# Second attention: where the keyed steps of each unit stand among the turns

**Profile.** How to read it: one execution, slowest core, us unless ns; L and a number is a source line. 1 busy time by engine, 2 the same in 40 slices (tenths; PEclk the granted TensorE clock), 3 DMA queues, 4 the chain that set the end, 5 groups by cost and what they waited for, 6 DMA issues and landing times. The chain is left out here.

```text
span 1792.6 us, 40238 instructions
## 1 busy us (share of the span) xinstructions
PE 1586.3 (88%) x14992; PEld 1183.4 (66%) x14992; DVE 1014.5 (57%) x2173; ACT 1075.5 (60%) x2636; POOL 522.3 (29%) x947
## 2 busy tenths in 40 slices
PE   2899999999999999998499977888899999959886
PEld 2788888888888888886377764343333333238775
DVE  5555566556555555564354535677788887024442
ACT  2766777767766776674443331267777878634332
POOL 2233233333232333331542210132234111034332
PEclk9899999999999999999699986599999999559998
DMA  6100001000100000000502427012200000000000
GB/s 224 45 5 4 4 10 40 5 3 10 43 5 3 4 13 5 1 3 4 171 1 95 147 88 256 8 32 60 61 20 2 1 2 2 1 10 1 13 13 24
DMA packets 47484, 64.47 MB, mean 36 GB/s; under 512 B 6208, under 2 KB 29152, under 8 KB 46816
## 3 DMA queue, kind: packets, MB, share of 16 engines
q1 hardware_dynamic: 39648, 51.20, 8.5%
q10 hardware_dynamic: 7680, 11.14, 2.0%
HBM read 41.08 MB, written 20.99 MB: 35 GB/s over the span
## 5 line engine op out<-in xcount | busy, mean ns | idle before, releaser
L1894 ACT ACTIVATE att_probs<-att_keyed_ps 128x512 f32<-128x512 f32 (+3 forms) x640 | 306.7, 532 | 143.0 <-PE att_keyed_ps L1802 129.4
L1903 DVE TENSOR_REDUCE att_maxima<-att_rows_ps 128x2 f32<-128x1024 f32 (+3 forms) x320 | 334.4, 1063 | 77.2 <-PE att_rows_ps L1787 41.3
L1821 PE MATMUL att_out_ps<-att_probs,values_v_ones 128*32 128x256 f32 (+1 forms) x2304 | 194.6, 413 | 4.7 <-ACT att_out_t L1877 4.3
L534 POOL TENSOR_TENSOR mem_v_rest<-mem_v,mem_beta_rest 128x512 f32<-128x512 f32 x64 | 82.1, 1284 | 303.7 <-DVE mem_probs L917 286.0
L559 POOL TENSOR_TENSOR mem_weighted_memory<-mem_from_memory,mem_beta 128x512 f32<-128x512 f32 x64 | 81.8, 1277 | 235.2 <-ACT mem_from_memory L776 235.2
L900 DVE TENSOR_TENSOR mem_memory<-mem_memory,mem_rows_ps 128x258 f32<-128x258 f32 x120 | 45.4, 420 | 144.5 <-PE mem_rows_ps L653 144.5
L828 ACT ACTIVATE mem_probs_t<-mem_turn_ps 128x256 f32<-128x256 f32 x64 | 24.5, 383 | 156.9 <-PE mem_turn_ps L722 156.9
L1821 PEld LDWEIGHTS att_out_ps<-att_probs,values_v_ones 128*32 128x32 f32 x2304 | 48.1, 113 | 82.1 <-ACT att_probs L1894 46.7
L896 DVE TENSOR_TENSOR mem_memory<-mem_memory,mem_rows_ps 128x516 f32<-128x516 f32 x64 | 44.3, 692 | 92.5 <-PE mem_rows_ps L653 92.5
L653 PE MATMUL mem_rows_ps<-mem_neg_delta,mem_sigma_k 64*128 64x129 f32 x1024 | 91.6, 297 | 3.2 <-DVE mem_att L924 1.9
L591 PE MATMUL mem_proj_ps<-mem_v_hi,mem_keyed_hi 128*128 128x256 f32 x256 | 77.7, 303 | 10.9 <-DVE mem_sigma L869 7.5
(11 more groups left out here) (294 smaller groups left out, 4694.5 us busy)
## 6 DMA issues: line engine op xcount, KB each, us to landing
q_parts<-front_parts SPq DMA_DIRECT2D x24, 256.0 KB
stacks_k_rest<-k_parts SPq DMA_DIRECT2D x24, 256.0 KB, 9.1
k_parts<-front_parts SPq DMA_DIRECT2D x18, 256.0 KB
stacks_q_odd<-q_parts ACTq DMA_DIRECT2D x16, 256.0 KB, 5.1
in_x<-L_attn_x SPq DMA_DIRECT2D x4, 512.0 KB, 5.6
raw_k<-L_attn_Wk SPq DMA_DIRECT2D x4, 512.0 KB, 4.7
raw_q<-L_attn_Wq SPq DMA_DIRECT2D x4, 512.0 KB, 5.5
raw_v<-L_attn_Wv SPq DMA_DIRECT2D x4, 512.0 KB, 6.7
```

What stands on the lines that cost most here:

```text
L534: pool.tensor_tensor(v_rest[b][:, p], v[b][:, p], beta_rest[:], ALU.mult).then_inc(v_rest_ready.sem, 1)
L1821: last = pe.matmul(out_ps[2 * HD * i:2 * HD * (i + 1), low:high], v_ones.weights(kb, side * PAIRS1 + 2 * g + hp), probs[:, s % 3, hp, side ...
L1894: act.activation(probs[:, s % 3, i // SIDES, i % SIDES, off:CHUNK], keyed_ps[:, (G * s + i) % 3, off:CHUNK], ACT.Exp, scale=HD ** -0.5).th ...
L1903: dve.reduce_max(maxima[:, :, hp, r, kc], rows_ps[:, place_of["rows", 2 * t + hp] % 2, :, 0:width], AX_X).then_inc(rows_read, 1)
```

**Old kernel.**

| what | before |
|---|---|
| median of 3 runs | 1791.42 us |
| profiled execution, own time | 1794.3 us |
| its span | 1792.6 us |
| TensorE busy | 1586.3 us (88%) |
| ScalarE busy | 1075.5 us (60%) |
| VectorE busy | 1014.5 us (57%) |
| exponentials of the keyed steps (L1894) | 640, 306.7 us busy |
| maxima of the row scores (L1903) | 320, 334.4 us busy |
| first row scores of the second attention | start at 1094.2 us |
| keyed scores (L1802) | 1139.3 to 1574.3 us |
| granted clock, mean of the execution | 0.931 |

**Reference program.**

```python
def _L1_attn_ref(x, w_qkv, b_qkv, w_out, b_out):
    H, Hd = 16, 16
    qkv = jnp.einsum('bsd,ed->bse', x, w_qkv) + b_qkv
    ...
    scores = jnp.einsum('bhqd,bhkd->bhqk', q, k) / math.sqrt(Hd)
    scores = scores + causal[None, None]
    attn = jax.nn.softmax(scores, axis=-1)
    out = jnp.einsum('bhqk,bhkd->bhqd', attn, v)
    out = jnp.transpose(out, (0, 2, 1, 3)).reshape(B, S, D)
    return jnp.einsum('bsd,ed->bse', out, w_out) + b_out
```

**Patch.** The fixed `LEAD` of 20 turns goes. Keyed step s now stands in turn `turn_of[s]`: at the earliest five turns after the last row step of its own unit, and at the earliest one turn after the keyed step ahead of it. All engines follow the same table, in which `step_at` gives the keyed step of a turn.

```diff
-        LEAD = R * CHUNKS + 4
-        TURNS = STEPS + LEAD + 5
...
+        AFTER_MAX = 5
+        turn_of = []
+        for s, (c, g, kb) in enumerate(E_STEPS):
+            at_maxima = min(e for e in ends if e >= s) + AFTER_MAX
+            turn_of.append(max(at_maxima, turn_of[-1] + 1 if turn_of else 0))
+        step_at = {t: s for s, t in enumerate(turn_of)}
+        TURNS = turn_of[-1] + 6
+
+        def ended(t):
+
+            return ends.index(step_at[t]) if step_at.get(t) in ends else None
+
         def out_unit(t):
-            return ends.index(t - LEAD - 4) if t - LEAD - 4 in ends else None
+            return ended(t - 4)
...
-                pool.wait_ge(exped, G * (centre_turns[i] - LEAD))
+                pool.wait_ge(exped, G * sum(t < centre_turns[i] for t in turn_of))
...
-            free_turns = [t for t in range(ends_of_chunk[1] + LEAD + 5, STEPS) if all(not e - 2 <= t <= e + 3 for e in ends)]
+            free_turns = [t for t in range(turn_of[ends_of_chunk[1]] + 5, STEPS) if all(not e - 2 <= t <= e + 3 for e in ends)]
...
-            work = [(s + LEAD, 1, mask_step, s) for s in diagonals]
+            work = [(turn_of[s], 1, mask_step, s) for s in diagonals]
             work += [(ends[k] + 1, 0, split_max, k) for k in range(len(ends))]
-            work += [(ends[k] + LEAD + 5, 2, divide, k) for k in range(len(ends))]
+            work += [(turn_of[ends[k]] + 5, 2, divide, k) for k in range(len(ends))]
...
             for t in range(TURNS):
-                e = t - LEAD
+                e, weighed = step_at.get(t, -1), step_at.get(t - 2, -1)
                 if out_unit(t) is not None:
                     turn_out(out_unit(t))
                 key_scores(e, 0)
                 row_scores(t, 0)
-                weigh(e - 2, 0)
+                weigh(weighed, 0)
                 key_scores(e, 1)
                 row_scores(t, 1)
                 if max_unit(t) is not None:
                     turn_max(max_unit(t))
-                weigh(e - 2, 1)
+                weigh(weighed, 1)
...
-            for s in range(STEPS + 5):
-                if s - 3 in ends:
-                    k = ends.index(s - 3)
-                    act.wait_ge(weighted, s - 2)
+            for t in range(TURNS):
+                if ended(t - 3) is not None:
+                    k = ended(t - 3)
+                    act.wait_ge(weighted, ends[k] + 1)
...
-                if s < STEPS:
+                if t in step_at:
+                    s = step_at[t]
```

More of the change, by code:

```diff
@@ L1870, in load_raw @@
                     act.dma_start(tile[:, at, :], source[:, at, :]).then_inc(raw_loaded, 16)
-            for s in range(STEPS + 5):
-                if s - 3 in ends:
-                    k = ends.index(s - 3)
-                    act.wait_ge(weighted, s - 2)
+            for t in range(TURNS):
+                if ended(t - 3) is not None:
+                    k = ended(t - 3)
+                    act.wait_ge(weighted, ends[k] + 1)
                     reach(act, out_turned, k)
                     act.activation(out_t[:], out_ps[:], ACT.Copy).then_inc(out_copied, 1)
-                if s - 4 in ends:
-                    k = ends.index(s - 4)
+                if ended(t - 4) is not None:
+                    k = ended(t - 4)
                     act.wait_ge(out_turned, k + 1)
@@ L1931, in _ @@
                     copy_max(max_unit(t))
-                if t - LEAD - 5 in ends:
-                    invert_sums(ends.index(t - LEAD - 5))
+                if ended(t - 5) is not None:
+                    invert_sums(ended(t - 5))
 def phase_back(nc, core, att, raw, gate_scale, up_scale, w_out, b_out, out):
```

**After the run.** New time over old: 1.0106, so slower.

| what | before | after |
|---|---|---|
| median | 1791.56 us (5 runs, 1780.54 to 1792.85) | 1818.61 us (5 runs, 1806.02 to 1836.83) |
| ratio after to before, 95% interval | | 1.0106 (1.0061 to 1.0152) |
| profiled execution, its span | 1792.6 us | 1832.8 us |
| granted clock, mean of that execution | 0.931 | 0.906 |

The kernel became slower.

A forecast was written before the change was run, and what follows sets the result against it. The prediction took TensorE as the limit wherever row scores and keyed steps share a turn. From 1791 us it added 10 for the start, took off 1 for later gaps and added 7 for the clock: 1807 us, within 1790 to 1830.

The forecast's parts named there:

- a pause at the start: At the first keyed step, turn 8, TensorE waits for unit 0's maxima, landing at about 1124 us: 15 us of pause.
- The clock's term: In the three gaps, a little under one fall of TensorE's clock, about 8 us a fall: 7 us added.
- the loss at the start: Up to turn 28 of the second attention: 15 us of pause, partly bought back by earlier keyed steps; 10 us lost.
- turn 28 at about 1174 us: Turn 28 of the second attention comes at about 1174 us against 1164 before, 10 us later.
- the forecast 1 us back: Later gaps of row scores alone take 2.5 us a turn in place of 2.7, giving back 1 or 2 us.
- The rival: At the start, maxima land early, keyed steps fill TensorE's 12 us idle, no clock fall: 1780 us; faster by over 1%: 0.09.

**Why the prediction was right, and where it was too small.**

The forecast was 1807 us within 1790 to 1830, 0.9% slower. The change measured 1818.61 us (ratio 1.0106, and 1.0196 when measured again). The direction held, and so did the two causes that the forecast named, a pause at the start and falls of TensorE's clock. The clock's term was mis-sized: 7 us were forecast, and it came to about 15.

Three words are used below. A turn is one pass of TensorE through its fixed order, with a row step, a keyed step or both (a mixed turn). A gap is one of the three places, turns 24 to 27, 60 to 63 and 112 to 115, where the change leaves four turns with row steps alone. The half clock is a granted clock of 0.50, or 1.2 GHz.

**The main cause is more time of TensorE at 1.2 GHz in the second attention.** Between turn 8 and turn 159, the last with row scores, two traces of the changed kernel show 135 and 152 us at the half clock, and the kernel before 60. That stretch took 426 and 430 us instead of 402. Over 46 runs of seven kernels, time against time at the half clock is a line with a slope of 0.31 us per us and a scatter of 1.6 us. By it the change's 48 us more at the half clock, in the mean of its runs, are 15 of the 25 us between the means, 1792.5 and 1817.8. That the clock costs this and isn't only a sign of a long run is shown by equal work at both levels: eight mixed turns, with 205 and 204 matmuls in the records, took 31.5 us at a mean clock of 0.58 and 21.7 us at 1.00.

**The pause is about 7 of the other 10 us.** The sum put the loss at the start at 10 us: TensorE stands 15 us at the first keyed step, in turn 8, until the maxima have landed, and part of it comes back. TensorE's idle there was 14.75 us. With that pause added alone to the kernel before, the last row scores came 8.5 us later in the trace, and at equal time at the half clock the kernel ran 7 us above before. With the pause taken out of the change (VectorE's wait went from 13.97 to 2.18 us), the kernel was 3 us above before at equal time at the half clock, the change 10. Yet it took 1828 us in the median of four runs, with 324 us at the half clock in the mean instead of 287. Whether taking the pause out brings more falls, or chance did, three and six runs don't tell. The split between pause and clock isn't sharp, since the pause itself lies in a stretch at the half clock. So the mechanism of this term was right and its size nearly so. The sum had before's turn 28 at 1164 us, where its trace has it at 1167.2; with that figure its own working gives 7.

**The clock was the term that was too small.** The prediction counted a little under one fall in three gaps, at 8 us a fall: 7 us. The price of a fall was near: with the turns of the third gap filled with extra matmuls, the clock stayed at 1.00, and this gap and the eight turns behind it took 29.1 us instead of 36.0 in one pair of kernels and 38.8 in another. The count was wrong. In the four traces of kernels with unfilled gaps, the clock stood at 1.00 on the way into six gaps, and it fell in all six; in two traces with filled gaps it stood at 1.00 on the way into four and held through all four. The first trace of the change has three stretches at the half clock behind turn 16, of 48, 48 and 31 us. With 75 us more at the half clock than before, its turns 8 to 159 took 24 us more, where 7 were forecast. The prediction said that a turn of rows alone leaves TensorE half idle, and it had read that the clock fell in the tail of before with TensorE busy 8.13 us of 10. The third gap had 7.15 us of work in 10.00, less than that, so even by its own rows each gap was likely to lose the clock.

**What the prediction left out.** It let the clock fall only in gaps. In both traces of the change it also fell in turn 17, and near turn 54, where keyed steps and row scores still shared every turn; and with the pause away and all gaps filled, it fell within 5 us behind the first two gaps, so filling them bought nothing. So the step "turn 28 at about 1174 us" was off by 13 us: it came at 1187. Turn 16 started at 1147.4, as the sum had it (1148); turns 16 to 27 took 39.5 us instead of 26, because the clock fell at 1150.6 and stayed at 0.50. Mixed turns lose the clock before the change too, twice in its trace between turns 40 and 100, but for 3.4 us each, where the change's falls near turn 54 lasted 48 and 7 us and those in turn 17 lasted 48 and 78 us. Ahead of a fall TensorE was busy 2.88 of 4 us before and 3.07 of 4 us after. The three long ones run on through a gap, which may be what keeps the clock low; but the one near turn 54 had lasted 26 us of mixed turns when its gap came, and with all gaps filled the clock still stayed at 0.50 for 75 us. Why isn't settled. No kernel was run with short leads and no gaps; the last chunk's units of sixteen steps need a lead of twenty.

**Behind turn 159 the runs differ whatever the kernel.** From turn 159 to the end all kernels do the same work, and the eight traces fall into two groups: 264 to 268 us with 44 to 58 us at the half clock, and 279 to 281 us with 96 to 105 us. That is again about 0.3 us for each us. Which of the two a run gets moves its time by some 15 us, and it isn't tied to the change: both groups hold a trace of the changed kernel.

**What the gaps cost without the clock is small, as forecast.** The third gap took 10.0 us, the same four turns of before 9.5; the second took 10.6 and before's 11.9, which gives the forecast 1 us back. With one gap and no pause the kernel ran 4 us above before at equal time at the half clock.

**The rival.** It was that early keyed steps fill TensorE's idle at the start, for 1780 us. With the pause taken out they did start then, at turn 8, and the best of its runs took 1809.16 us; at equal time at the half clock it stood 3 us above before, not 12 below. The idle only moved: eight turns of rows alone at the start, and four at each of three later places.

Of TensorE's clock the Trainium skill, "TensorE: Matmul & The Clock Gate", section "What's actually happening", says that the throttled state is the default and that activity releases it. The filled and unfilled third gap agree with it (1.00 against 0.68). The long stretches in mixed turns don't follow from it: TensorE was busy 44.72 of 47.80 us at 0.50 behind the fall near turn 54. Its table under "Terms" prices throttled time at one half. The runs show 0.31, and the measurement decides. That the rest hides behind VectorE and ScalarE or in TensorE's waits is likely, and not shown.

**What to carry to other kernels.**

When a reordering keeps all work and the number of turns, ask where the turns with one kind of work now stand. At the start the clock stood at 0.50 in every trace here, so they had no clock to lose. In the middle of a dense stretch each such gap of 10 us that was entered at full clock lost it, for 20 to 38 us. A consumer that is moved forward meets what its data queued behind: look at the queue of the transfer, not only at when its source is ready. And where a kernel's runs scatter, plot their time against the time at the low clock before comparing them: here this took the scatter within a kernel from some 10 us to 1.6, and split a 25 us loss in two.

**What the runs showed of the hardware.**

- Extra matmuls can make a stretch faster. With 26 more in the records of a stretch of 10 us, that stretch and the next eight turns took 29.1 us instead of 36.0. In two other gaps the clock held as well, but fell within 5 us behind them, and nothing was won.
- The clock doesn't come back soon under dense work: behind the third gap of the kernel that starts its keyed steps at turn 16, TensorE was busy 24.97 of 26.00 us, at a mean clock of 0.66. But it can: the kernel before had it back after 3.4 us.
- Two runs of one kernel on one chip differ mostly by their falls. Before ran from 1775.39 to 1801.68 us on one chip, at mean clocks of 0.947 and 0.927: 75 us more at the half clock, which at 0.31 are 23 of the 26 us.
